# Expert matrices loaded and split in the last attention batch, and the rest of that batch set between the blocks of the first expert chunks

## The chip, the cores and the metric

The kernel runs on one core of a Trainium2 chip. The metric is the device time of one execution in microseconds; the kernel before took 1318.04 us (median of three runs).

## The reference

A transformer layer in float32, for 16 sequences of 512 tokens with 128 channels: latent attention with 16 heads and rotary parts, a residual and a layer norm, then a mixture of 16 experts (four chosen per token) with a shared expert, a residual and a layer norm.

```python
x = layernorm(x + attn(x))               # attn: 16 heads, causal softmax, out @ W_o
sg, su = xf @ shared_gate_w.T, xf @ shared_up_w.T
shared_out = silu(sg) * su @ shared_down_w.T
combine = ...                            # (S, E): sigmoid scores of the 4 chosen experts, normalised
g = einsum('sc,ech->esh', xf, gate_w)
u = einsum('sc,ech->esh', xf, up_w)
h = silu(g) * u
routed = einsum('esh,ehc->sc', h * combine.T[:, :, None], down_w)
x = layernorm(x + shared_out + routed)
```

## The kernel before

The kernel has two phases, and each of the five engines has its own hand-ordered program.

**Attention phase.** It works batch by batch (16 batches). `make_items` gives each item of work a place on one common axis: batch c starts at s = 40c, and each of its 40 score steps has an `exp` item there. `PLAN` sorts the items, and every engine walks through the same list (`attend`) and does its own part of each item: for an `exp`, TensorE makes 512 columns of scores (L1153), ScalarE takes the exponential (L702), and GpSimd zeroes the future entries after every fifth (L591). `max` items stand 23 places ahead: TensorE makes the scores once more (L1131) and VectorE takes the maxima (L883, L878). `rows` and `place` bring the maxima into the key stack; `pv` weights the values (L1170), `turn` transposes (L1176) and VectorE divides by the sums (L896, L898). Then come `turn_heads` (L1181), `project_out` (L1186), `norm` and `x1` on VectorE with a power on GpSimd (L905 to L922, L596), `turn_x1` (L1191) and `logits` (L1196), and six `route` items on VectorE (L928 to L976). Each batch leaves its normed rows, their transpose and the expert weights in memory.

Items of the last batch that fall behind its last `exp` are in two lists:

```python
MAIN = [item for at, _, item in PLAN if at < LAST]
AFTER = [item for at, _, item in PLAN if at >= LAST and item[0] != "route"]
AFTER_ROUTES = [item for at, _, item in PLAN if at >= LAST and item[0] == "route"]
```

`AFTER` holds `pv` of the last head group, `turn`, `turn_heads`, `project_out`, `norm`, `x1`, `turn_x1` and `logits`. PSUM banks 2 and 3 are scratch for such items, handed out by `scratch_table`.

**Expert phase.** It works in 16 chunks, one per batch. A chunk has six blocks of 128 hidden rows, two of the shared expert first. For a block TensorE makes gate and up, three matmuls each (high times high, high times low, low times high: L1206 to L1208), and, for the four routed blocks, spreads the expert weights with one more (L1235); ScalarE takes silu (L769) and the high part (L778), VectorE multiplies (L1003, L1007), GpSimd takes the low part (L605). The chunk before is projected down in between, three matmuls per block (L1242 to L1244), turned (L1251) and normed. At a chunk's end TensorE transposes the next chunk's expert weights (L1217), for which it waits until VectorE has weighted the third routed block. The function `chunk(c, q)` of each engine writes this order out.

Between the phases each engine does as follows. SyncE loads the gate and up matrices (L512) and the first chunk's inputs (L522, L523) when it has come through its list, since their room in `probs` is free only then. ScalarE takes the matrices' high parts (L749) and the first chunk's (L756), VectorE clears two tiles and takes the low parts (L982 to L984), and GpSimd makes the 0/1 matrix `picks` that spreads the weights (L620 to L625), which ScalarE rounds (L785). `AFTER` is done, and TensorE then waits for all of it before chunk 0. The routes follow, one after each block of chunk 0 from the second on, on VectorE alone.

## Time and profile before

| | |
|---|---|
| median of 3 runs | 1318.04 us (1315.55 to 1318.8) |
| the profiled execution's own time | 1306.79 us |
| its span, first to last instruction | 1305.1 us |
| busy: TensorE, VectorE, ScalarE, GpSimd | 1163.6, 1015.5, 708.8, 707.4 us |
| TensorE's mean granted clock, 1.0 is full speed | 0.975 |

The profiled execution is 0.9% shorter than the median. Its own time is 1.7 us more than its span. In the profile each engine's busy time is what its instructions took, without waits; an instruction's idle time before it names who ended the wait.

### The profile page before, as it was taken

How to read it: one execution, taken by the hardware profiler on the slowest of the kernel's cores; microseconds unless marked ns; L12 is line 12 of the kernel's file. 1: busy time of each engine (PE TensorE's matmuls, PEld its weight loads, DVE VectorE, ACT ScalarE, POOL GpSimd, SP SyncE). 2: the span in 40 equal slices, each digit the busy share in tenths (PEclk: the TensorE clock that was granted, in tenths of full speed). 3: DMA queues.
4: the chain of work that ended last, by engine and by line, in shares of the span. 5: the costliest groups of instructions: out<-in, count | busy, mean ns of one | idle time of the engine just before them, and what ended most of it. 6: DMA issues, size and time to landing. Idle time of an engine off the chain costs nothing.

```text
span 1305.1 us, 23121 instructions
## 1 busy us (share of the span) xinstructions
PE 1163.6 (89%) x7608; PEld 833.0 (64%) x7608; DVE 1015.5 (78%) x2649; ACT 708.8 (54%) x1249; POOL 707.4 (54%) x882
## 2 busy tenths in 40 slices
PE   3578999999899999999989999999999659999996
PEld 2256676666666666666666666666666347887885
DVE  5277789888888889898888888798878366777776
ACT  2125665656555555666555665556656435555553
POOL 4435555555546455555545565555553236677674
PEclk9789999999999999999999999999999869999999
DMA  2768777786777686777867776868761111122111
GB/s 62 161 174 177 181 165 194 168 195 182 158 185 166 168 186 181 175 187 165 194 160 192 186 154 179 189 175 180 183 157 48 51 55 44 51 59 68 51 51 49
DMA packets 111943, 186.17 MB, mean 143 GB/s; under 512 B 24432, under 2 KB 66768, under 8 KB 108752
## 3 DMA queue, kind: packets, MB, share of 16 engines
q1 hardware_dynamic: 106192, 158.47, 50.3%
q10 hardware_dynamic: 5632, 26.22, 8.0%
q8 instruction: 62, 1.02, 0.3%
q14 instruction: 57, 0.47, 0.1%
HBM read 44.63 MB, written 38.27 MB: 64 GB/s over the span
## 4 chain that ended last, share of the span: by engine, by line
PE 55%; DVE 24%; POOL 5%; ACT 4%; SPq 4%; issue 4%; DMA 3%; ACTq 0%; DVEq 0%; POOLq 0%
PE psum L1170 8%; PE psum L1131 6%; PE psum L1153 6%; DVE turned L864 6%; PE psum L1114 5%; DVE nm L883 5%; PE psum L1110 4%; SPq L485 3%; PE psum L1206 3%; PE psum L1208 3%; PE psum L1207 3%; DMA qs<-low 3%; PE psum L1135 2%; DVE nm L878 2%; POOL probs L591 2%
## 5 line engine op out<-in xcount | busy, mean ns | idle before, releaser
L702 ACT ACTIVATE probs<-psum 128x512 f32<-128x512 f32 x640 | 374.0, 595 | 242.8 <-PE psum L1153 171.0
L883 DVE TENSOR_REDUCE nm<-psum 128x1 f32<-128x512 f32 (+2 forms) x768 | 354.7, 505 | 51.7 <-PE psum L1135 50.0
L1153 PE MATMUL psum<-qs,ks 122*128 122x512 f32 (+3 forms) x1024 | 325.5, 379 | 8.2 <-ACT probs L702 7.8
L575 POOL TENSOR_TENSOR turned<-turned 128x512 f32<-128x512 f32 x128 | 163.4, 1276 | 294.3 <-DVE turned L864 294.0
L1131 PE MATMUL psum<-ks,qs 120*128 120x512 f32 (+3 forms) x1024 | 274.7, 331 | 39.2 <-DVE nm L883 22.4
L1131 PEld LDWEIGHTS psum<-ks,qs 120*128 120x128 f32 x1024 | 185.0, 193 | 72.7 <-DVE nm L883 30.5
L864 DVE TENSOR_TENSOR turned<-psum,table 128x1024 f32<-128x1024 f32 x128 | 156.6, 1223 | 74.9 <-PE psum L1114 28.5
L1153 PEld LDWEIGHTS psum<-qs,ks 122*128 122x128 f32 x1024 | 172.4, 194 | 50.2 <-issue 32.1
L580 POOL TENSOR_TENSOR low<-turned,high 128x1024 fp32r<-128x1024 f32 x64 | 151.7, 2370 | 91.2 <-ACT high L696 91.2
L591 POOL TENSOR_SCALAR_AFFINE_SELECT probs<-probs 128x256 f32<-128x256 f32 (+1 forms) x384 | 173.2, 482 | 0.0
L605 POOL TENSOR_TENSOR qs<-probs,ks 128x512 fp32r<-128x512 f32 x96 | 123.8, 1290 | 85.9 <-ACT ks L778 84.2
L1135 PE MATMUL psum<-maskb,identb 128*128 128x256 bf16 (+1 forms) x640 | 170.0, 266 | 0.0
L1170 PE MATMUL psum<-probs,va 128*32 128x512 f32 (+3 forms) x2048 | 152.8, 439 | 2.3 <-POOL probs L591 1.1
L1110 PE MATMUL psum<-xt,wkr 128*128 128x512 f32 x256 | 127.7, 622 | 21.4 <-DVE low L868 16.8
L1170 PEld LDWEIGHTS psum<-probs,va 128*32 128x32 f32 x2048 | 60.5, 110 | 86.6 <-issue 64.7
L696 ACT ACTIVATE high<-turned 128x1024 fp32r<-128x1024 f32 x64 | 67.7, 1057 | 66.8 <-POOL turned L575 66.7
L769 ACT ACTIVATE probs<-psum 128x512 f32<-128x512 f32 x96 | 56.9, 594 | 80.7 <-PE psum L1208 80.7
L1135 PEld LDWEIGHTS psum<-maskb,identb 128*128 128x128 bf16 x640 | 62.8, 98 | 57.6 <-issue 22.2
L878 DVE TENSOR_REDUCE nm<-psum 128x2 f32<-128x512 f32 x128 | 87.4, 683 | 9.8 <-PE psum L1135 9.7
L1003 DVE TENSOR_TENSOR probs<-psum,probs 128x512 f32<-128x512 f32 x96 | 66.2, 690 | 36.9 <-ACT probs L769 26.0
L1110 PEld LDWEIGHTS psum<-xt,wkr 128*128 128x128 f32 x256 | 45.1, 196 | 60.5 <-issue 31.7
L1206 PE MATMUL psum<-high,qs 128*128 128x512 f32 x192 | 79.1, 412 | 3.8 <-DVE probs L1003 2.1
(170 smaller groups left out, 1830.2 us busy)
## 6 DMA issues: line engine op xcount, KB each, us to landing
ks<-high SPq DMA_DIRECT2D x256, 128.0 KB, 2.6
qs<-high SPq DMA_DIRECT2D x256, 128.0 KB, 3.3
content_rows<-high SPq DMA_DIRECT2D x64, 256.0 KB, 2.8
ks<-low SPq DMA_DIRECT2D x128, 128.0 KB, 4.9
qs<-low SPq DMA_DIRECT2D x128, 128.0 KB, 3.4
qs<-content_rows ACTq DMA_DIRECT2D x64, 192.0 KB
ks<-content_rows ACTq DMA_DIRECT2D x64, 192.0 KB
content_rows<-low SPq DMA_DIRECT2D x32, 256.0 KB, 3.3
```

The lines of the kernel that those rows point to most:

```text
L575: pool.tensor_tensor(out=turned[:, k, 0, :], in0=turned[:, k, 0, :], in1=turned[:, k, 1, :], op=ALU.add).then_inc(s_rot, 1)
L580: pool.tensor_tensor(out=low[:, use % 2, :, :], in0=turned[:, :, 0, :], in1=high[:, use % 2, :, :].bitcast(f32), op=ALU.subtract).then_inc ...
L591: pool.affine_select(out=part, in_=part, compare_op=ALU.is_ge, fill=0.0, base=0, pattern=[[0, part.shape[1]], [1, P]], channel_multiplier= ...
L605: pool.tensor_tensor(out=hid_lo[q][CHUNK_ORDER[n]], in0=hid[n % HR], in1=hid_hi[q][CHUNK_ORDER[n]].bitcast(f32), op=ALU.subtract).then_inc ...
L702: act.activation(probs[:, (u // 2) % 2, PS * (u % 2) + k, :], psum[:, 4 + m % 2, :], ACT.Exp, scale=SCALE).then_inc(s_exp, 1)
L864: dve.tensor_tensor(turned[:, k, :, :], psum[:, 2:4, :], table[:, :, :], ALU.mult).then_inc(s_read2, 1)
L883: a = dve.tensor_reduce(nm[:, g % 2, qt, h:h + 1], psum[:, MAX_BANKS[(SB * c + m) % 3], c0:c0 + (qt + 1) * P], AX.X, ALU.max, negate=True)
L1110: a = pe.matmul(dst, wkr[:, d, blk, :, :, :].rearrange("p h d f -> p (h d f)"), xt[:, :], start=True, stop=True)
L1131: pe.matmul(psum[:, MAX_BANKS[(SB * c + m) % 3], c0:c0 + w], qs[0:STACK_ROWS, s, qt * P:qt * P + P], ks[0:STACK_ROWS, s, 0:w], start=n == ...
L1135: pe.matmul(diagonal, identb[:, :], maskb[:, 0:diagonal.shape[1], :], start=False, stop=True).then_inc(s_mx, 1)
L1153: a = pe.matmul(psum[:, 4 + m % 2, c0:c0 + w], ks[0:STACK_ROWS + 2, s, kt * P:kt * P + P], qs[0:STACK_ROWS + 2, s, kt * P:T], start=True, ...
L1170: a = pe.matmul(psum[SLOT * j:SLOT * j + SLOT, 7, kt * P:T], va[:, c % 2, kt, h * VW:h * VW + SLOT], probs[:, u % 2, at, c0:c0 + w], start ...
```

## The change

Six new items stand in the last batch, and they need other places in the chip's memory. The load of the matrices goes to `turned`, which is free after the last rotary pair, as does the first chunk's transposed input; its expert weights go to `kvn`, and `picks` to `xt`. PSUM bank 6, which held maxima, becomes a third scratch bank for what is left of the last batch. `pv` alone stays ahead of chunk 0. The other seven items of `AFTER` and the routes are put one by one behind the blocks of chunks 0, 1 and 2 (`left_over`).

```diff
+    s, c = SB * (B - 1), B - 1
+    put(s - 5, "load_matrices", c)
+    put(s + 3, "picks", c)
+    put(s + 6, "matrices_high", c)
+    put(s + 8, "matrices_low", c)
+    put(s + 10, "picks_high", c)
+    put(s + 12, "first_split", c)
...
-SCRATCH_BANKS = (2, 3)
+SCRATCH_BANKS = (2, 3, 6)
...
-            n = 0 if age[0] <= age[1] else 1
+            n = 2 if t >= len(MAIN) else 0 if age[0] <= age[1] else 1
...
+TAIL = AFTER[1:6] + [None] + AFTER[6:] + AFTER_ROUTES
+def left_over(c, n):
+    return [item for item in TAIL[HB * c + n:HB * c + n + 1] if item]
```

On SyncE the load is an item, and the down matrices are loaded ahead of what is left of the batch. On ScalarE, VectorE and GpSimd:

```diff
+                    elif kind == "load_matrices":
+                        after(sp, s_lo, pair_number(c, NB - 1) + 1)
+                        for dst, src in ((w_in[:, 0, :], gate), (w_in[:, 1, :], up), (w_in[:, 2, 0:HS], sgate), (w_in[:, 2, HS:], sup)):
+                            sp.dma_start(dst, src).then_inc(s_we, 16)
...
+                        sp.dma_start(xdt[0], x1t_dram[0]).then_inc(s_dxt[0], 16)
+                        sp.dma_start(cwd[0].rearrange("p n e -> p (n e)"), cw_dram[0]).then_inc(s_dxt[0], 16)
...
+                    elif kind == "matrices_high":
+                        act.wait_ge(s_we, 16 * 4)
+                        act.activation(w_hi, w_in, ACT.Copy).then_inc(s_wh, 1)
...
+                    elif kind == "matrices_low":
+                        for half in range(2):
+                            dve.wait_ge(s_mv[half], moved(NB * B - 2 + (NB * B + half) % 2))
+                        after(dve, s_exp, SB * c)
+                        dve.memset(picks_r.bitcast(f32), 0.0)
+                        dve.memset(qs[:, 2 * HPS + 6:2 * HPS + 8, :].bitcast(f32), 0.0).then_inc(s_clear, 1)
+                        dve.wait_ge(s_wh, 1)
+                        dve.tensor_tensor(w_lo, w_in, w_hi.bitcast(f32), ALU.subtract).then_inc(s_wl, 1)
...
+                    elif kind == "first_split":
+                        after(pool, s_xh, 1)
+                        pool.tensor_tensor(out=x_lo[0], in0=xdt[0], in1=x_hi[0].bitcast(f32), op=ALU.subtract).then_inc(s_xl, 1)
...
                         pool.tensor_tensor(out=hid_lo[q][CHUNK_ORDER[n]], in0=hid[n % HR],
                                            in1=hid_hi[q][CHUNK_ORDER[n]].bitcast(f32), op=ALU.subtract).then_inc(s_hl, 1)
+                        attend(left_over(c, n))
```

`attend(left_over(c, n))` stands at the end of a block in the same way on ScalarE, VectorE and TensorE. TensorE's waits:

```diff
                     elif kind == "down" and within(c, 1, B + 1):
                         if n == 0:
                             after(pe, s_wdl, 1)
+                            after(pe, s_read[2], SINGLES_MADE[2])
                             after(pe, s_yc, c - 1)
...
             chunk(-1, 1)
-            attend(AFTER)
-
-            pe.wait_ge(s_on, GROUPS * B)
+            attend(AFTER[:1])
+
             for n in range(2):
                 pe.wait_ge(s_read[n], SINGLES_MADE[n])
+            pe.wait_ge(s_read2, DOUBLES_MADE)
             pe.wait_ge(s_wl, 1)
-            pe.wait_ge(s_wh, 3)
+            pe.wait_ge(s_wh, 1)
```

**TensorE between the phases.** The order before, from the transposes of the first chunk's weights on, through the last `pv` to the first gate matmuls:

```order
L1217 MATMUL psum<-ident,probs 16x128 x4
L1170 MATMUL psum<-probs,va 32x512 x4
L1170 MATMUL psum<-probs,va 32x384 x4
L1170 MATMUL psum<-probs,va 32x256 x4
L1170 MATMUL psum<-probs,va 32x128 x4
L1176 MATMUL psum<-ident,x1t 128x128 x4
L1181 MATMUL psum<-ident,on 128x128 x4
L1186 MATMUL psum<-wo,x1t 128x128 x4
L1191 MATMUL psum<-ident,x 128x128 x4
L1196 MATMUL psum<-rw,x1t 128x16 x4
L1206 MATMUL psum<-high,qs 128x512
```

The same engine and place in the changed kernel, from the end of `pv` on (L1241 to L1243 are the gate and up matmuls, L1211 is `turn`, L1216 `turn_heads`):

```order
L1205 MATMUL psum<-probs,va 32x128 x4
L1241 MATMUL psum<-high,qs 128x512
L1242 MATMUL psum<-low,qs 128x512
L1243 MATMUL psum<-high,qs 128x512
L1241 MATMUL psum<-high,qs 128x512
L1242 MATMUL psum<-low,qs 128x512
L1243 MATMUL psum<-high,qs 128x512
L1211 MATMUL psum<-ident,x1t 128x128 x4
```

The five groups between `pv` and chunk 0 have moved behind blocks: `turn`, `turn_heads`, `project_out` behind blocks 0, 1 and 2 of chunk 0, `turn_x1` and `logits` behind blocks 0 and 1 of chunk 1.

**VectorE in the last batch.** Before, between the splitting of the third group's maxima and the residual of batch 14 (`nm<-psum` are maxima):

```order
L891 TENSOR_TENSOR nmx<-nm,nmx 128x4x4
L883 TENSOR_REDUCE nm<-psum 128x1 x5
L905 TENSOR_TENSOR xr<-psum,xr 128x512
L878 TENSOR_REDUCE nm<-psum 128x2
L911 BN_STATS st<-xr 128x6 x4
```

The same place now:

```order
L921 TENSOR_TENSOR nmx<-nm,nmx 128x4x4
L913 TENSOR_REDUCE nm<-psum 128x1 x2
L936 MEMSET high 128x512
L937 MEMSET qs 128x1024
L939 TENSOR_TENSOR qs<-turned,qs 128x1536
L913 TENSOR_REDUCE nm<-psum 128x1 x3
L944 TENSOR_TENSOR xr<-psum,xr 128x512
L908 TENSOR_REDUCE nm<-psum 128x2
```

Three instructions now stand in the middle of five reductions that empty the maxima's banks.

**ScalarE from chunk 0 into chunk 1.** Before, from the last silu of chunk 0 on (L778 high parts, L761 the next chunk's weights, L788 the down matrices):

```order
L769 ACTIVATE probs<-psum 128x512
L778 ACTIVATE ks<-probs 128x512 x2
L761 ACTIVATE qs<-psum 16x512
L788 ACTIVATE ks<-probs 128x768
L769 ACTIVATE probs<-psum 128x512 x2
L778 ACTIVATE ks<-probs 128x512
```

The same place now (L802 is silu, L811 a high part, L776 the copy of `turn_x1`, L780 the exponential of `logits`):

```order
L802 ACTIVATE probs<-psum 128x512
L811 ACTIVATE ks<-probs 128x512 x2
L794 ACTIVATE qs<-psum 16x512
L818 ACTIVATE ks<-probs 128x768
L802 ACTIVATE probs<-psum 128x512
L776 ACTIVATE x1t<-psum 128x512
L802 ACTIVATE probs<-psum 128x512
L811 ACTIVATE ks<-probs 128x512
L780 ACT_TABLE_LOAD
L780 ACTIVATE sc<-psum 128x64
L802 ACT_TABLE_LOAD
L802 ACTIVATE probs<-psum 128x512
```

The copy and the exponential have come in behind blocks 0 and 1, and with the exponential two table loads.

## Rows read from the trace of the kernel before

**Rows 1.** Busy time by stretch: TensorE, its weight loads, VectorE, ScalarE, GpSimd; clock, DMA share, GB/s.

```profile
993.30:1006.80 13.50, 13.50 (x120) 10.49 (x112) 10.89 (x34) 9.33 (x17) 4.51 (x11) 1.00 0.01 4
...
1027.70:1054.70 27.00, 10.34 (x64) 5.93 (x64) 8.33 (x21) 5.96 (x11) 5.44 (x9) 0.63 0.22 65
1054.70:1073.00 18.30, 11.91 (x40) 8.62 (x40) 13.36 (x29) 7.34 (x13) 6.36 (x5) 0.78 0.23 62
1073.00:1089.30 16.30, 15.21 (x63) 12.04 (x64) 11.30 (x30) 9.07 (x16) 10.61 (x8) 0.91 0.01 3
...
1103.60:1117.90 14.30, 14.30 (x68) 11.49 (x67) 10.80 (x27) 8.19 (x15) 9.91 (x9) 1.00 0.21 59
```

**Rows 2.** TensorE's timeline between the phases: start, us, instruction, idle time before and releaser.

```profile
1033.97 1.01 PE L1217 MATMUL psum<-ident,probs 128*16 128x128 f32 x4 [6.86 <-DMA probs<-weights_kept]
1034.91 4.04 PE L1170 MATMUL psum<-probs,va 128*32 128x512 f32 x32
...
1054.76 0.77 PE L1206 MATMUL psum<-high,qs 128*128 128x512 f32 x1 [1.73 <-ACT high L785]
1055.32 0.63 PE L1207 MATMUL psum<-low,qs 128*128 128x512 f32 x1
1055.74 0.63 PE L1208 MATMUL psum<-high,qs 128*128 128x512 f32 x1
...
1059.01 0.40 PE L1207 MATMUL psum<-low,qs 128*128 128x512 f32 x1
1059.25 0.40 PE L1208 MATMUL psum<-high,qs 128*128 128x512 f32 x1
...
1073.08 1.01 PE L1217 MATMUL psum<-ident,probs 128*16 128x128 f32 x4 [4.35 <-DVE probs L1007]
```

**Rows 3.** TensorE's timeline in the last batch.

```profile
997.47 0.48 PE L1153 MATMUL psum<-qs,ks 122*128 122x384 f32 x2
...
1002.07 2.36 PE L1170 MATMUL psum<-probs,va 128*32 128x512 f32 x32
```

**Rows 4.** VectorE's timeline: last batch, between the phases, and chunk 0.

```profile
997.63 2.13 DVE L883 TENSOR_REDUCE nm<-psum 128x1 f32<-128x384 f32 x5
...
1034.86 0.48 DVE L982 MEMSET high<- 128x512 f32 x1 [7.23 <-ACT qs L749]
1035.51 0.91 DVE L983 MEMSET qs<- 128x1024 f32 x1 [0.16 <-issue]
1036.34 1.75 DVE L984 TENSOR_TENSOR qs<-probs,qs 128x1536 fp32r<-128x1536 f32 x1
...
1047.29 1.86 DVE L922 TENSOR_SCALAR x<-xr,mv,rstd 128x128 f32<-128x128 f32 x4 [1.13 <-POOL rstd L596]
...
1070.24 1.24 DVE L956 TENSOR_TENSOR masked<-sbias,gmask 128x64 f32<-128x64 f32 x1
```

**Rows 5.** ScalarE's timeline: start of the kernel, and between the phases.

```profile
14.75 1.28 ACT L640 ACT_TABLE_LOAD   x1 [14.75 <-PE psum L1043]
16.04 1.08 ACT L640 ACTIVATE table<-psum 128x512 f32<-128x512 f32 x2
...
1033.11 1.49 ACT L749 ACTIVATE qs<-probs 128x1536 fp32r<-128x1536 f32 x1 [5.37 <-DMA probs<-in_sup]
1034.50 0.62 ACT L756 ACTIVATE high<-probs 128x512 fp32r<-128x512 f32 x1
...
1053.24 1.26 ACT L785 ACTIVATE high<-probs 16x512 fp32r<-16x512 f32 x2
1054.53 1.28 ACT L769 ACT_TABLE_LOAD   x1
```

**Rows 6.** GpSimd's timeline between the phases.

```profile
1028.03 1.35 POOL L591 TENSOR_SCALAR_AFFINE_SELECT probs<-probs 128x512 f32<-128x512 f32 x3
...
1046.24 1.01 POOL L596 TENSOR_TENSOR rstd<-ve,mhalf 128x4 f32<-128x4 f32 x1 [9.77 <-DVE ve L917]
...
1047.80 0.60 POOL L622 TENSOR_SCALAR_AFFINE_SELECT probs<-probs 16x512 f32<-16x512 f32 x1
1048.47 0.60 POOL L625 TENSOR_SCALAR_AFFINE_SELECT probs<-probs 16x512 f32<-16x512 f32 x1
```

**Rows 7.** Groups of instructions from 1054.7 to 1090: busy, mean ns, idle before.

```profile
L605 POOL TENSOR_TENSOR qs<-probs,ks 128x512 fp32r<-128x512 f32 x11 | 14.2, 1287 | 23.3 <-ACT ks L778 23.3
...
L1003 DVE TENSOR_TENSOR probs<-psum,probs 128x512 f32<-128x512 f32 x12 | 8.3, 691 | 14.3 <-PE psum L1208 9.9 <-ACT probs L769 4.2
```

More of the change, by code:

```diff
@@ L163 @@
 HB = FH // P
-ROUTING_AT = 1
 ROUTED = FE // P
@@ L327, in mla_moe_kernel @@
         s_xr = sem("residual_loaded")
-        s_made = [sem(f"scratch{k}_made") for k in range(2)]
-        s_read = [sem(f"scratch{k}_read") for k in range(2)]
+        s_made = [sem(f"scratch{k}_made") for k in range(3)]
+        s_read = [sem(f"scratch{k}_read") for k in range(3)]
         s_made2 = sem("both_scratch_made")
@@ L529, in chunk @@
                     sp.dma_start(out[c - 2].rearrange("(n p) d -> p n d", p=P), yd[q]).then_inc(s_out[q], 16)
-            chunk(-1, 1)
+            chunk(0, 0)
+            sp.wait_ge(s_pv, GROUPS * B)
+            for dst, src, n in ((wdn[:, 0:FE], down, ROUTED), (wdn[:, FE:], sdown, HB - ROUTED)):
+                sp.dma_start(dst.rearrange("p (k c) -> p k c", c=C), src.rearrange("(k p) c -> p k c", p=P)).then_inc(s_wd, 16)
             attend(AFTER)
@@ L534, in _ @@
             sp.wait_ge(s_keptt, 16 * B)
-            sp.wait_ge(s_pv, GROUPS * B)
-            for dst, src, n in ((wdn[:, 0:FE], down, ROUTED), (wdn[:, FE:], sdown, HB - ROUTED)):
-                sp.dma_start(dst.rearrange("p (k c) -> p k c", c=C), src.rearrange("(k p) c -> p k c", p=P)).then_inc(s_wd, 16)
-            chunk(0, 0)
             chunk(1, 1)
@@ L731, in attend @@
                         act.activation(ot[:, :], psum[:, 7, :], ACT.Copy).then_inc(s_oc, 1)
+                    elif kind == "matrices_high":
+                        act.wait_ge(s_we, 16 * 4)
+                        act.activation(w_hi, w_in, ACT.Copy).then_inc(s_wh, 1)
+                    elif kind == "picks_high":
+                        act.wait_ge(s_pick, 3)
+                        act.wait_ge(s_clear, 1)
+                        for row in (0, LOW):
+                            act.activation(picks_r[row:row + E, :], picks, ACT.Copy).then_inc(s_wh, 1)
+                    elif kind == "first_split":
+                        for half in range(2):
+                            act.wait_ge(s_mv[half], moved(NB * B - 2 + (NB * B + half) % 2))
+                        act.wait_ge(s_dxt[0], 32)
+                        act.activation(x_hi[0], xdt[0], ACT.Copy).then_inc(s_xh, 1)
                     elif kind == "turn_heads":
@@ L745, in _ @@
             attend(MAIN)
-            for q in range(2):
-                act.wait_ge(s_mv[q], moved(NB * B - 2 + (NB * B + q) % 2))
-            act.wait_ge(s_we, 16 * 4)
-            act.activation(w_hi, w_in, ACT.Copy).then_inc(s_wh, 1)
             def chunk(c, q):
                 for kind, n, block in CHUNK_ITEMS:
-                    if kind == "split" and within(c, -1, B - 1):
+                    if kind == "split" and within(c, 0, B - 1):
                         after(act, s_dxt[1 - q], 32 * count_of(c + 1))
@@ L778, in chunk @@
                             act.activation(hid_hi[q][done], hid[m % HR], ACT.Copy).then_inc(s_hh, 1)
+                        attend(left_over(c, n))
             chunk(-1, 1)
-            attend(AFTER)
-            act.wait_ge(s_pick, 3)
-            for row in (0, LOW):
-                act.activation(picks_r[row:row + E, :], picks, ACT.Copy).then_inc(s_wh, 1)
+            attend(AFTER[:1])
             chunk(0, 0)
```

68 lines of the change are left out of this document (35 added, 33 removed).

## Prediction

> **What bounds the kernel now.** I read the busy times by stretch first. In a settled expert chunk TensorE is busy for all of 14.30 us, and in the middle of the last batch for all of 13.50: there only TensorE's own work and what holds it up count. Between the last scores and chunk 0 it is otherwise: 27.0 us in which TensorE is busy for 10.3 at a mean clock of 0.63, and no other engine for more than 8.4. Chunk 0 takes 18.3 us for 40 matmuls, with VectorE busy for 13.4 [rows 1]. So the place to save is a chain of waits. TensorE's timeline names its links: 6.86 us until the first chunk's weights have landed, `pv` in 4.04 us where 2.36 is usual, the five groups of what is left of the batch, chunk 0 at 1054.76, and a last wait of 4.35 us for VectorE before the transposes at 1073.08 [rows 2, 3]. From 1089.3 on a chunk follows the other every 14.3 us, and nothing of the change touches chunks from the fourth on. The gain is therefore how much earlier the settled pace is reached, less what the last batch grows by.
>
> **What the last batch pays.** Into a stretch in which TensorE has no idle time [rows 1] come, on VectorE, two clears and the low parts, 0.48, 0.91 and 1.75, in sum 3.14 us [rows 4]; on ScalarE the matrices' high parts, `picks` and the first chunk, 1.49 + 1.26 + 0.62 = 3.4 us [rows 5]; on GpSimd 1.3 for the first chunk's low part [rows 7] and some 1.7 for `picks`, two pieces of 0.60 and an estimated 0.5 for the fill [rows 6]. Bounds: nothing, if all of it falls into other engines' slack; 3.14 + 3.4 = 6.5 if none does. I followed it through the timeline. TensorE may be two exponentials ahead: the 1.49 us on ScalarE make the scores at 997.47 [rows 3] wait some 0.6; `picks` and the first chunk find room in ScalarE's 4 us of idle time here (13.5 less 9.3) [rows 1]. VectorE's block stands in five reductions that took 2.13 us without a gap [rows 4], and behind it TensorE's next maxima find their bank unread: 0.9 more. VectorE has 2.6 us of idle time in the stretch (13.5 less 10.9) [rows 1], so of 3.14 about 2 are taken up and the fourth group's maxima come 2.5 late, of which TensorE has by then lost 1.5: 1.0 more. In all 0.6 + 0.9 + 1.0 = **2.5 us**. The loads themselves cost nothing: they are issued more than 10 us before ScalarE wants them, and before they were issued in the middle of the gap and ended at 1033.11 [rows 5]. What is queued behind them on SyncE is the store of weights and of batch 14's rows, which nobody waits for here.
>
> **What the gap becomes.** GpSimd masks the last exponentials at 1028.03 for 1.35 [rows 6], so `pv` can begin at about 1029.5, 2.5 later with the above, 1032.0; at full clock it takes 2.3. Let t = 0 be its end, **1034.3**. Chunk 0 began at 1054.76 [rows 2]: this is 20.5 us earlier. All that follows is what is given back.
>
> **Chunks 0 to 2, walked through.** Unit prices: a matmul every 0.235 us at full clock, 0.43 at half [rows 2], a group of four transposes 0.35 (14.30 less 58 matmuls, halved) [rows 1]; ScalarE 0.62 per 512 columns and 1.28 per table load [rows 5]; VectorE 0.69 per multiplication, GpSimd 1.29 per low part [rows 7], 1.01 for the power [rows 6], `x1` at most 1.86 [rows 4], 1.45 where GpSimd stands still beside it, an estimate. The handing over costs 0.1 to 0.15 each time.
>
> Chunk 0. The copy for `turn` and the table load end at 2.1, silu of block 0 at 2.7, its product at 3.5, then VectorE's two for `turn` at 4.05; `turn_heads` at 4.2 after 1.1 us of waiting. After that TensorE runs through blocks 2 to 5 until 11.7, with the projection between. VectorE has five left-over pieces, about 5 us, beside 6.9 of its own and weights the third routed block at 12.9; TensorE's transposes for chunk 1 end at 13.5. (Before, this took 18.3.)
>
> Chunk 1, the costly one. `x1` needs GpSimd's power, which stands behind the low part of block 4, which waits for ScalarE's high part, which waits for VectorE: 12.9, 13.6, 14.95, 15.95, and `x1` ends at 17.4. TensorE has had only block 0 to do, until 14.9: **2.65 idle**. ScalarE meanwhile has stood at the high part of block 5, whose product comes behind `x1`, until 18.9; high part, weights, down matrices, silu of block 0, copy of `turn_x1`: 21.7. TensorE, after block 1, waits for it from 19.3: **2.55 idle**. Then `logits`, and the down projection waits until ScalarE has loaded a table and taken the exponential, 24.4: **1.9 idle**. From 24.6 TensorE walks on and reaches the transposes for chunk 2 at 35.1. VectorE however has the first three routes in there. In chunk 0 before, VectorE was busy for 13.36 us, of which 8 multiplications make 5.5: the three routes took 7.8 [rows 1, 7], where the same add for `masked` took 1.24 us beside GpSimd's work [rows 4]. So the third block is weighted at 36.7, the transposes begin at 36.85: **1.75 idle**.
>
> Chunk 2. TensorE may do block 0 and must then turn chunk 0's result, which ScalarE copies behind chunk 1's last high part, and that waits for the third route: 42.35 instead of 38.7, **3.7 idle**. The last two routes, the norm and the output are on VectorE in this chunk, 3 us more than the 10.8 of a settled one [rows 1], and chunk 3's transposes begin at **56.7**, about 2 later than the matmuls alone need. Chunk 3 gives up a last 0.9.
>
> **The sum.** 1034.3 + 56.7 = 1091.0 against 1103.6 before [rows 1]: 12.6, less 0.9: **11.7 us**, or as a balance: chunk 0 begins 20.5 earlier and is 4.8 shorter, chunk 1 is 7.1 longer (23.4 against 16.3), chunk 2 by 5.6, chunk 3 by 0.9. The profiled execution of 1306.8 would become 1295.1. Its own level is 11 us under the median of the runs, 1318.04; I take the difference off the median: **1306.3**. What a measurement can tell from no change is about 0.3%, 4 us.
>
> **A rule against it.** A table load is followed at once by the next ScalarE instruction: load at 14.75 for 1.28, activation at 16.04; and one starts 0.03 after the instruction ahead [rows 5]. So I take 1.3 for a switch. The Trainium skill, "ScalarE: Activation LUTs", section "What ACT_TABLE_LOAD costs", counts a drain of about 1.38 us on top, 2.66 for each switch; the trace does not show it. By it the two added switches of chunk 1 would take 2.8 us more of ScalarE's time.
>
> **The rivals.**
> - *The waits are shorter than I walk them.* For: every one hangs on an order across three engines, and one link that comes 1 us early takes the next with it; without GpSimd beside them the routes need 1 us less each. If the routes cost 4.5 instead of 7.8 and half of the 8.85 us of waits in chunk 1 goes, it is 11.7 + 3.3 + 4.4 = 19.4: about 1298.6. Against: the low parts follow the products at once, so GpSimd is at work just when routes stand. Chance 0.20.
> - *The last batch takes all of it*, 6.5 instead of 2.5, and the waits of 2.65 and 3.7 are each followed by matmuls at the lower clock. After the wait of 4.35 chunk 1 had a mean clock of 0.91 over 16.3 us [rows 1, 2], so 3 us at half, half of them lost: 1.5, twice. 11.7 - 4 - 3 = 4.7, about 1313.3. Chance 0.15, for all between this and 1 us slower.
> - *The long switch.* The drain would stand between `logits` and the down projection, and again before the next silu: 2 x 1.38, and 11.7 - 2.8 = 8.9, 1309.1. The row of a load with no gap on either side speaks against it. Chance 0.05. It is the rule cited above.
> - *Slower: TensorE's clock stays at its lower level.* Between 1027.7 and 1054.7, with waits everywhere, it was 0.63, and chunk 0 began at half speed with 0.63 us per matmul; from 1059 on it was full [rows 1, 2]. If the waits of chunks 1 and 2 kept it at 1.2 GHz, their 116 matmuls take 0.2 us more each, 23; and if chunk 3 starts low too, 58 more, 12. Waits hide some 13 of it. Then 11.7 - 35 + 13 = -10: 1328. It decides from about 120 matmuls on that run low. Against: chunk 1 before followed a wait of 4.35 and its mean over 16 us was high again. Chance 0.05.
> - *The change does not do what it says*: the loads land late and ScalarE stands in the last batch. They would have to land more than 10 us later than they did. Chance under 0.01.
>
> **How the numbers follow.** Forecast 0.54 with its own range 1302 to 1311; shorter waits 0.20, around 1298; all of it taken 0.15, 1311 to 1319; long switch 0.05; clock 0.05. The range 1297 to 1314 leaves out a little of the second and third and the fifth. Faster by more than 4 us: forecast, shorter waits, the switch and a third of the third, 0.84; same 0.11; slower 0.05.
>
> **What would show it.** In the profile after: `pv` right behind the last scores, taking 2.4 us; the span from the last exponential to the first gate matmul under 8 us; TensorE waiting in chunk 1 for `x1`, for the copy of `turn_x1` and for the exponential of `logits`, and at chunk 2 for ScalarE's copy; the last batch 1 to 4 us longer; a settled chunk still 14.3. The prediction is wrong if these waits are not there, or if TensorE works through chunks 1 and 2 at a clock under 0.9.

## The result, and the profile after

The changed kernel takes **1304.1 us** (median of 4 runs, 1302.4 to 1306.0), the one before 1318.4 (4 runs, 1315.6 to 1318.9): ratio **0.9896, 95% interval 0.9875 to 0.9917**, 14.3 us less. The forecast was 1306.3, 11.7 less. A later measurement of the same pair gave 1301.4 (12 runs, 1297.7 to 1309.3) and 1314.0 (35 runs, 1303.2 to 1327.3): ratio 0.9923, interval 0.9895 to 0.9951; the run of 1327.3, at a lower clock, was a slow one and isn't in the ratio. That forecast and result agree says little about the steps, so I go to the traces.

The profiled execution of the changed kernel lasted 1305.98 us (span 1304.1). It can't be laid over the one of before by the clock on the wall: up to batch 14 the two programs are the same, yet the changed one is 4.4 us late there. I therefore count from a fixed point ahead of the change, the start of `pv` of group 2 of batch 14, to the transposes of the next chunk's expert weights (token transposes for short) that end chunk 4, the fifth; they stand for "the sixth chunk". This stretch is called the whole below, and its part from the first gate product on the chunks. In before these are at

```profile
978.34 1.06 PE L1170 MATMUL psum<-probs,va 128*32 128x512 f32 x8 [0.79 <-POOL probs L591]
...
1132.17 0.49 PE L1217 MATMUL psum<-ident,probs 128*16 128x128 f32 x3
```

and in the changed kernel at

```profile
982.73 0.64 PE L1205 MATMUL psum<-probs,va 128*32 128x512 f32 x4 [0.81 <-POOL probs L614]
...
1131.25 0.38 PE L1252 MATMUL psum<-ident,probs 128*16 128x128 f32 x2
```

153.8 us against 148.5: inside the stretch that the change touches, this execution gains **5.3 us**, not 11.7. Behind it both have 172.9 us to the end. The busy times by stretch, which answer to [rows 1], show where it went (columns as there; the stretches are: end of the last batch, the gap, chunks 0 to 4):

```profile
1010.00:1037.40 27.40, 23.20 (x164) 13.70 (x152) 13.46 (x58) 17.24 (x33) 9.44 (x22) 0.88 0.10 30
1037.40:1043.29 5.89, 4.20 (x37) 1.46 (x37) 1.10 (x4) 1.19 (x3) 1.49 (x4) 0.71 0.22 56
1043.29:1056.87 13.58, 11.41 (x61) 9.06 (x57) 8.38 (x21) 8.91 (x15) 6.38 (x5) 1.00 0.10 29
1056.87:1083.98 27.11, 18.15 (x74) 14.07 (x75) 13.98 (x29) 11.76 (x20) 11.68 (x9) 0.86 0.13 41
1083.98:1102.27 18.29, 15.74 (x67) 12.31 (x67) 16.31 (x51) 8.41 (x16) 9.94 (x8) 0.92 0.14 41
1102.27:1116.97 14.70, 14.31 (x66) 11.47 (x67) 11.20 (x27) 8.70 (x16) 9.82 (x8) 1.00 0.22 64
1116.97:1131.25 14.28, 14.28 (x67) 11.48 (x66) 10.77 (x27) 8.19 (x15) 9.91 (x9) 1.00 0.20 59
```

The gap of 27.0 us has shrunk to 5.9, chunk 0 from 18.3 to 13.6; chunk 1 has grown from 16.3 to 27.1 and chunk 2 to 18.3, with VectorE busy for 16.3 of it. TensorE's timeline (as [rows 2]) names the waits in the order of the walk: VectorE's third block, `x1`, the copy of `turn_x1`, the exponential of `logits` in front of the down projection; then half clock until 1073.1; and in chunk 2 VectorE again and ScalarE's copy:

```profile
1039.69 3.67 PE L1205 MATMUL psum<-probs,va 128*32 128x512 f32 x32 [0.99 <-POOL probs L614]
1043.29 0.50 PE L1241 MATMUL psum<-high,qs 128*128 128x512 f32 x1
...
1056.87 0.60 PE L1252 MATMUL psum<-ident,probs 128*16 128x128 f32 x4 [1.64 <-DVE probs L1040]
...
1061.03 0.63 PE L1226 MATMUL psum<-ident,x 128*128 128x128 f32 x4 [2.17 <-DVE x L961]
...
1065.18 1.04 PE L1231 MATMUL psum<-rw,x1t 128*128 128x16 f32 x8 [2.14 <-ACT x1t L776]
1067.91 0.76 PE L1280 MATMUL psum<-ks 128*128 128x512 f32 x1 [1.70 <-issue]
1068.48 0.63 PE L1281 MATMUL psum<-qs,ks 128*128 128x512 f32 x1
...
1083.98 1.01 PE L1252 MATMUL psum<-ident,kvn 128*16 128x128 f32 x4 [2.96 <-DVE probs L1040]
...
1088.79 0.66 PE L1289 MATMUL psum<-ident,probs 128*128 128x128 f32 x4 [1.55 <-ACT probs L798]
```

The last three output products (`pv`) of the last batch took 4.05, 3.60 and 3.67 us. Before, the first two of these took 2.36, as that of [rows 3]; the third, which there stands in the gap, took 4.04 [rows 2]. With a window laid on each, the clock was half for most of it, with hardly any idle time in them:

```profile
1010.00:1018.00 8.00, 6.42 (x52) 4.31 (x40) 6.76 (x19) 5.41 (x11) 4.97 (x10) 1.00 0.12 33
1018.30:1022.30 4.00, 4.00 (x33) 1.69 (x33) 0.00 (x0) 0.98 (x2) 0.00 (x0) 0.57 0.01 4
1022.30:1029.50 7.20, 5.65 (x36) 4.25 (x32) 1.80 (x6) 6.15 (x12) 2.98 (x8) 0.95 0.23 73
1029.59:1033.20 3.61, 3.61 (x34) 1.24 (x33) 3.07 (x21) 0.60 (x1) 0.00 (x0) 0.65 0.02 5
1039.69:1043.29 3.60, 3.60 (x33) 1.16 (x33) 0.40 (x1) 0.00 (x0) 0.00 (x0) 0.63 0.33 82
```

### The profile page after: what moved, and what is told of

It is laid out like the page before. It is cut to its first block, busy times and chain, and to the rows that moved or that the text cites. A ratio compares the mean times of both kernels' runs of the same rounds, so it can differ in the third digit from the quotient of the medians.

```text
span 1304.1 us, 23143 instructions
## 1 busy us (share of the span) xinstructions
PE 1166.7 (89%) x7608; PEld 832.5 (64%) x7608; DVE 1018.0 (78%) x2649; ACT 710.8 (55%) x1251; POOL 709.5 (54%) x882
## 4 chain that ended last, share of the span: by engine, by line
PE 49%; DVE 27%; SPq 6%; issue 5%; ACT 5%; DMA 5%; POOL 3%; ACTq 1%; DVEq 0%; POOLq 0%
PE psum L1205 7%; DVE turned L894 6%; PE psum L1166 6%; SPq L501 5%; DVE nm L913 5%; PE psum L1188 5%; PE psum L1149 5%; DMA qs<-low 4%; PE psum L1243 3%; PE psum L1241 3%; PE psum L1242 3%; PE psum L1145 2%; DVE nm L908 2%; PE psum L1170 2%; ACT high L721 2%
## 5 line engine op out<-in xcount | busy, mean ns | idle before, releaser
L1145 PE MATMUL psum<-xt,wkr 128*128 128x512 f32 x256 | 129.3, 629 | 21.5 <-DVE low L898 16.8
L802 ACT ACTIVATE probs<-psum 128x512 f32<-128x512 f32 x96 | 56.9, 593 | 73.7 <-PE psum L1243 73.5
L908 DVE TENSOR_REDUCE nm<-psum 128x2 f32<-128x512 f32 x128 | 87.3, 682 | 10.0 <-PE psum L1170 9.9
L1241 PE MATMUL psum<-high,qs 128*128 128x512 f32 x192 | 78.9, 411 | 0.0
```

The source lines that it names most:

```text
L1145: a = pe.matmul(dst, wkr[:, d, blk, :, :, :].rearrange("p h d f -> p (h d f)"), xt[:, :], start=True, stop=True)
```

## The experiments

Each profile was measured between the same fixed points; "to last scores" and "to first gate" count from the first of them. All columns are us and come from the starts of TensorE's rows as above; "ratio" is that of the timed runs to before on the same chip (6 to 12 runs each, before 11 to 35; in the changed kernel's first line 4 and 4).

```
kernel           to last   to first  first gate  whole    ratio to before
                 scores    gate      to sixth c.
before            48.8      76.4      77.4       153.8
before, again     48.7      76.7      77.4       154.0
changed           54.6      60.6      88.0       148.5    0.9896 (0.9875-0.9917)
changed, again    51.4      57.5      88.0       145.5    0.9923 (0.9895-0.9951)
loads only        51.4      70.7      77.1       147.7    0.9965 (0.9938-0.9992)
left-overs only   50.4      63.1      88.3       151.3    0.9964 (0.9942-0.9987)
spare products    52.2      56.9      90.7       147.6    0.9960 (0.9938-0.9983)
power first       54.6      60.5      89.6       150.0    0.9967 (0.9941-0.9992)
routes spread     51.4      57.6      87.3       144.9    0.9944 (0.9917-0.9970)
combined          52.3      56.9      86.3       143.2    0.9920 (0.9897-0.9944)
bank 7            51.4      57.4      87.6       145.0    0.9959 (0.9938-0.9979)
bank 7, all       52.3      56.9      86.0       142.9    0.9906 (0.9876-0.9936)
spare in chunks   54.3      61.1      89.4       150.5    0.9961 (0.9938-0.9983)
spaced            52.3      57.0      81.4       138.4    0.9846 (0.9806-0.9886)
```

The third column is the steadiest: 77.4, 77.4 and 77.1 where the left-overs stand ahead of chunk 0, 88.0 twice for the changed kernel. The executions themselves scatter far more: the start of `pv` of group 2 of batch 14, with the same program ahead of it, lies between 978.3 and 987.6 in the fourteen profiles. Differences of 1 to 3 us are therefore read here, and the timed ratios, whose intervals reach 3 us and more to each side, only bear out the larger ones.

**Before, once more.**

> The kernel of before, unchanged, profiled once more. Its first profile lasted 1306.79 us, 11.3 below its median of 1318.04, and in it TensorE ran its last batch at full clock (window 1006.80 to 1027.70 at 1.00), where the changed kernel's profile, near that kernel's median, shows 0.85 in the same stretch and output products of 3.6 us. If the first profile was simply an execution in which the clock stayed up, a second one near 1318 shows the last batch of before with its output products at 3.4 to 3.7 us as well, and the last batch did not lose them by the change. If the change lowered the clock there (the rival), the second profile again has 2.36 us for each, at whatever total.

Measured: 1310.97 us, span 1309.2. The output products inside the last batch took 2.36 us again (the last one, in the gap, 3.92), and the stretch 154.0 against 153.8. So the first profile of before was no special case inside the stretch: of the 4.1 us between the two spans all but 0.2 lie ahead of the fixed point. It does not settle what lowered the clock in the changed kernel's profile: before kept it in both, but at 1311 us neither was the execution near 1318 that the expectation asked for.

**The loads alone.**

```diff
-TAIL = AFTER[1:6] + [None] + AFTER[6:] + AFTER_ROUTES
+TAIL = [None] + AFTER_ROUTES
...
-            attend(AFTER[:1])
+            attend(AFTER)
```

(the second on each of the four engines, ahead of chunk 0)

> Half of the change: the matrices are loaded and split in the last batch, but everything left of that batch comes ahead of the first expert chunk, as before. The walk's theory: the 20 us between the last output product and the first gate product shrink only by what the loads and splits held, since turn_y, the x1 transposes, the logits and the routes still stand there. GpSimd, VectorE and ScalarE are free for them, so chunk 0 starts 4 to 8 us earlier, the last batch takes 2 to 6 more, and the total gains 1 to 5 us against before (1313 to 1317 by the medians). Rival, that the early loads are the whole gain: 10 us or more of the 14.3 stay.

**The left-overs alone.**

```diff
-    put(s - 5, "load_matrices", c)
-    put(s + 3, "picks", c)
-    put(s + 6, "matrices_high", c)
-    put(s + 8, "matrices_low", c)
+    put(s + 39.1, "load_matrices", c)
+    put(s + 39.2, "picks", c)
+    put(s + 39.6, "matrices_high", c)
+    put(s + 39.7, "matrices_low", c)
...
```

> The other half: the matrices are loaded and split after the last score product, as before, and only the left-overs stand between the blocks of the first chunks. The last batch then takes what it took before. By the walk the first gate product waits for loads and splits, some 6.9 us of DMA and then 4 to 6 of ScalarE and VectorE, and the waits in chunks 1 and 2 stay as they are: a gain of 5 to 12 us against before. Rival, that the left-overs between blocks cost as much as they save (their waits add up to 12 us in the changed kernel): no gain, within 2 us of before.

Measured: 0.9965 (4.6 us) and 0.9964 (4.7), in the stretch 6.2 and 2.6 us. The loads alone gain what I gave them by the ratio, and a little more in the stretch. The left-overs alone stay under the 5 to 12 us expected; 1.7 of what their stretch lacks is one output product at half clock (4.06 us) in this profile. The left-overs, with the loads made, bring the first gate product forward from 70.7 to 57.5 us and lengthen the chunks from 77.1 to 88.0: 13.1 gained, 10.9 given back. More than four fifths of what the left-overs gain comes back as waits in chunks 1 and 2.

**The clock in the last batch.**

```diff
+                        if c == B - 1 and m >= 18:
+                            if m == 18:
+                                after(pe, s_mxr, SB * B)
+                            pe.matmul(psum[:, 0, 0:256], ks[0:STACK_ROWS + 2, s, kt * P:kt * P + P],
+                                      qs[0:STACK_ROWS + 2, s, 0:256], start=True, stop=True)
```

> The changed kernel with one additional 256-column product behind each of the last score steps of the last batch, whose result nobody reads (work added, outputs the same). Theory, that the granted clock fell because TensorE had idled between the score products: the clock of 1015 to 1038 rises from 0.85 towards 1.0, the output products come back from 3.6 to about 2.4 us, and the total falls by 2 to 5 us against the changed kernel (ratio to before about 0.986). Rival, that the output products are slow because of what they wait for or read and not because of the clock, or that the clock falls for another reason: the products stay at 3.4 us or more, and the extra ones cost 22 x 0.11 to 0.21 = 2 to 5 us, or nothing where ScalarE sets the pace of the batch.

Measured: the output products at full clock, all three; the windows laid on them:

```profile
1016.59:1018.90 2.31, 2.31 (x33) 0.96 (x33) 0.00 (x0) 0.60 (x1) 0.00 (x0) 1.00 0.02 7
...
1026.35:1028.70 2.35, 2.35 (x34) 1.00 (x33) 2.08 (x14) 0.58 (x1) 0.00 (x0) 1.00 0.03 7
1035.29:1037.58 2.29, 2.29 (x33) 0.94 (x33) 0.40 (x1) 0.00 (x0) 0.00 (x0) 1.00 0.51 129
```

The clock theory holds: it is not what the products read or wait for. The last of them, behind a wait, took 3.6 us or more in all ten profiles without these spare products and 2.4 in all four with them. Of the other two, both fell to half clock in three of the ten profiles (the changed kernel, power first, spare in chunks), the second alone in one (left-overs only), and none in the four with spare products; four in ten against none in four could be chance, the last product's ten against none isn't. The left-overs alone have the last batch of before up to and beyond that place, so the early loads aren't needed for the clock to fall; whether they make it likelier stays open. In time it is 0.7 to 3.7 us at the first gate product, with the 0.9 that the spare products add to the last batch already off. But the chunks took 2.7 more in this profile, and the ratio shows no gain. VectorE's output norm fell beside GpSimd's operations in chunk 2 (last section: 3.65 us, 2.74 in the changed kernel, 1.34 undisturbed), which is 0.9 of it. The clock took more: it was 0.83 in chunk 2 and 0.89 in chunk 3, against 0.92 and 1.00 in the changed kernel, and some eleven 512-column products ran there at 0.43 instead of 0.235 us, against three. Chunk 3, in which TensorE waited for nothing, shows that part alone:

```profile
1098.35:1114.02 15.67, 15.67 (x67) 12.73 (x68) 11.20 (x27) 8.72 (x16) 9.81 (x8) 0.89 0.21 61
```

**The changed kernel, once more.**

> The changed kernel, unaltered, timed beside the variants. The first measurement gave 0.9896 to before, 14 us. Between fixed points of the traces the change is worth far less: from the output product of group 2 of batch 14 to the token transposes of the sixth expert chunk before takes 153.8 and 154.0 us in its two profiles, the changed kernel 148.5. Theory: that 5.4 us is the whole effect, so the ratio here is 0.994 to 0.998. Rival: the two kernels differ elsewhere too (start, batches), and the ratio is again 0.990.

Measured: 0.9923, between the two. This execution had the full clock in the last batch, and the stretch is 145.5 us: **8.4 less than before**, of which 3.0 had been lost to the clock in the first profile. The interval, 6.4 to 13.8 us on 1314, holds the 8.4.

**The power first.** GpSimd's `attend(left_over(c, n))` moves ahead of the low part in its block.

> In the changed kernel GpSimd's power for the last batch's norm stands behind the low part of the next chunk's hidden activations (1.28 us); here it stands ahead of it. By the walk x1 comes 1 to 3 us earlier, TensorE's wait of 2.17 us before turn_x1 goes and the one before the logits shrinks or stays: 1 to 3 us less between the first gate product and the sixth chunk (88.0 us before this edit). Rival, that another chain (the VectorE blocks and norm statistics) holds x1 just as late: the wait stays above 1.5 us and nothing is gained.

Measured: the chunks take 89.6 us, 1.6 more, ratio 0.9967. TensorE's wait for `x1` fell from 2.17 to 0.98 and chunk 1 was 1.8 us shorter; but chunk 2 was 2.4 longer and chunk 3 1.0: as in the run with spare products, VectorE's output norm fell beside GpSimd's operations there, up to 1.36 us a piece where 0.34 is usual, and the clock was again 0.83 and 0.89. The wait was rightly read; what it gave came back one chunk later.

**The routes at every second block.**

```diff
-TAIL = AFTER[1:6] + [None] + AFTER[6:] + AFTER_ROUTES
+TAIL = AFTER[1:6] + [None] + AFTER[6:] + [item for route in AFTER_ROUTES for item in (route, None)]
...
-            attend(AFTER_ROUTES)
-            sp.wait_ge(s_keptw, 16 * B)
             for c in range(2, B + 2):
                 chunk(c, c % 2)
+                if c == 3:
+                    attend(AFTER_ROUTES)
+                    sp.wait_ge(s_keptw, 16 * B)
```

> The six routing steps of the last batch stand at every second block of chunks 1 to 3 instead of every block of chunks 1 and 2 (the load that needs their result is waited for later on SyncE). VectorE ends TensorE's waits at the third chunk's transposes (2.96 us) and at the fourth's (1.00), and chunk 2 lasts 18.3 us. If the routing steps on VectorE make these waits, chunks 1 to 3 become 2 to 4 us shorter together. Rival, that the delay comes from the earlier waits and the low clock behind them and is only seen on VectorE: under 1 us.

**All three.**

> The spare products of the earlier run, the power first and the routes spread, all in one. The gains concern different waits: clock of the last batch's output products (3 to 4 us at the first gate product), x1 (1 to 3), routes (2 to 4). If they add, from the group-2 output product of batch 14 to the sixth chunk 148.5 us becomes 139 to 143, and the time is 5 to 9 us below the changed kernel's. Rival, seen in the run with spare products (3.7 us won at the first gate product, 2.8 lost again by the sixth chunk): what is won ahead is lost to waits in chunks 2 and 3, and under 3 us remain.

Measured: the routes alone 87.3 us for the chunks, 0.7 less: chunk 1 became 3.1 shorter, chunk 2 1.9 longer and chunk 3 0.5. The combination 86.3 and 143.2 in all, ratio 0.9920 where the changed kernel has 0.9923. Against its undisturbed profile (145.5) 2.3 us are won, against the 148.5 that the expectation starts from 5.3. The rivals' figures were right for the undisturbed level: what is taken out of one place comes back in the next.

**Another bank, and the chain spaced.**

```diff
-SCRATCH_BANKS = (2, 3, 6)
+SCRATCH_BANKS = (2, 3, 7)
...
-TAIL = AFTER[1:6] + [None] + AFTER[6:] + AFTER_ROUTES
+TAIL = AFTER[1:6] + [None, None, AFTER[6], None, AFTER[7]] + AFTER_ROUTES
```

TensorE's wait for the bank moves from the first down product to the first `turn_y`, and SyncE's stores of `x1` and its transpose behind `chunk(1, 1)`, that of the weights behind chunk 3. The second kernel adds the spread routes and the spare products.

> The changed kernel with its left-overs in PSUM bank 7 instead of 6 (so that the first down product need not wait for ScalarE's exponential) and the chain spaced: turn_x1 two blocks after x1, the logits two blocks after turn_x1, the routes behind them. In the changed kernel TensorE waits 2.16, 2.13 and 1.70 us at these three places and then runs some 12 products at half clock (2.4 us). If waits behind each other are what the left-overs cost, first gate product to sixth chunk falls from 88.0 us to 80 to 83, and the time is 5 to 8 us below the changed kernel's. Rival, that VectorE, ScalarE and GpSimd simply have that much more work in these chunks and TensorE waits for them elsewhere: 86 us or more.

> The same with the routes at every second block and the spare products in the last batch (work added, outputs the same). If both had added what they did in their own runs (0.7 us in the chunks, 0.7 to 3.7 us in the last batch), the stretch from the group-2 output product of batch 14 to the sixth chunk comes to 134 to 139 us, where the changed kernel has 145.5 to 148.5, and the ratio to before to 0.982 to 0.988. Rival, as in the run above: 143 us as in the combined kernel, ratio 0.992.

Measured: 87.6 and 86.0 us for the chunks; the rivals were right. All three waits that the edit aims at are gone, and the stretch has hardly moved (145.0 and 142.9; the timed ratio of the first, 0.9959, is rather worse than the changed kernel's). This is TensorE in the second kernel, where two others stand in their place:

```profile
1056.48 0.60 PE L1258 MATMUL psum<-ident,probs 128*16 128x128 f32 x4 [1.63 <-DVE probs L1041]
1061.14 0.50 PE L1247 MATMUL psum<-high,qs 128*128 128x512 f32 x1 [1.98 <-DVE probs L1037]
1065.64 0.79 PE L1285 MATMUL psum<-ks 128*128 128x512 f32 x1 [3.09 <-POOL qs L656]
```

and VectorE, which is what they wait for in the end:

```profile
1055.64 0.69 DVE L1041 TENSOR_TENSOR probs<-psum,probs 128x512 f32<-128x512 f32 x1
1059.38 1.11 DVE L962 TENSOR_SCALAR x<-xr,mv,rstd 128x128 f32<-128x128 f32 x4 [3.04 <-POOL rstd L633]
1060.41 0.68 DVE L1037 TENSOR_TENSOR probs<-psum,probs 128x512 f32<-128x512 f32 x1
```

VectorE stands for 3.04 us at `x1`, waiting for GpSimd's power, while the product of the next hidden block (L1037) is ready behind it. The wait of 2.17 us on TensorE in the changed kernel was only the visible end of this one: there VectorE waits just as long:

```profile
1059.76 1.12 DVE L961 TENSOR_SCALAR x<-xr,mv,rstd 128x128 f32<-128x128 f32 x4 [3.04 <-POOL rstd L632]
```

**TensorE kept busy in its waits.** 9 spare products ahead of `turn_x1`, 8 ahead of `logits`, 6 ahead of the first down product, 10 ahead of chunk 2's transposes; the fifth place that the expectation names was left out. The 8 came to stand behind the wait for the bank and not ahead of it.

> The changed kernel with spare 512-column products, whose result nobody reads, ahead of five waits of TensorE in chunks 1 and 2 (9, 8, 6, 10 and 5 of them, 0.23 us each at full clock, a little less than each wait; work added, outputs the same). TensorE then waits for the same results but does not idle. If its idling lowers the granted clock behind the waits (0.63 from 1060 to 1065 us), the clock stays at 1.0 through chunks 1 and 2 and the products there take 0.23 us each: 2 to 4 us less from first gate product to sixth chunk (88.0). Rival, that the low clock costs nothing, being hidden behind VectorE and ScalarE: within 1 us, or longer by the products themselves.

Measured: 89.4 us, 1.4 more.

```profile
1057.31 2.22 PE L1084 MATMUL psum<-high,qs 128*128 128x512 f32 x9
...
1063.71 3.61 PE L1084 MATMUL psum<-high,qs 128*128 128x512 f32 x8 [2.12 <-ACT x1t L776]
1067.12 1.08 PE L1239 MATMUL psum<-rw,x1t 128*128 128x16 f32 x8
1068.04 1.61 PE L1084 MATMUL psum<-high,qs 128*128 128x512 f32 x6
1069.89 0.47 PE L1292 MATMUL psum<-ks 128*128 128x512 f32 x1 [0.24 <-issue]
1070.20 0.40 PE L1293 MATMUL psum<-qs,ks 128*128 128x512 f32 x1
```

The 9 hid the wait for `x1` and cost nothing; the 8, at half clock and behind a wait of 2.12, cost 3.6 us; behind them the down products ran at full clock, 0.40 a row instead of 0.63. So spare products raise the clock here too, but at this place they cost more than the 2.4 us that they save. It says nothing on what 8 products ahead of the wait would have done.

**VectorE's order and load.**

```diff
-TAIL = AFTER[1:6] + [None] + AFTER[6:] + AFTER_ROUTES
+TAIL = AFTER[1:5] + [None, AFTER[5], None, AFTER[6], None, AFTER[7]] + [item for route in AFTER_ROUTES for item in (None, route, None)]
```

with bank 7, the spare products of the last batch, and SyncE's store of the weights behind chunk 5.

> The kernel of the run with bank 7, spread routes and spare products, with x1 one block later on VectorE (turn_x1 and the logits stay where they were) and the routes at every third block of chunks 1 to 4. In that run VectorE itself stood still for 3.04 us in front of x1, waiting for GpSimd's power, with the products of the hidden block queued behind it; TensorE then waited 1.98 us for that block and 3.09 for the down matrices' low part, also late, and VectorE was busy 16.6 of the 19.0 us of chunk 2. If VectorE's order is what the left-overs cost, these waits fall below 1 us together with the clock's drop behind them: first gate product to sixth chunk 78 to 82 us instead of 86.0, the stretch from group 2 of batch 14 to the sixth chunk 135 to 139 us, and the ratio to before 0.986 to 0.990. Rival, as in every variant so far: the work comes back as waits elsewhere, 85 us or more, ratio 0.991 to 0.992.

Measured: **1295.4 us** (1290.7 to 1300.4, 6 runs) against 1313.0, ratio **0.9846, interval 0.9806 to 0.9886**; the chunks 81.4 us, the stretch 138.4. By the ratios to before it beats the changed kernel too (0.9896 and 0.9923), though the first of those intervals (from 0.9875) overlaps this one (to 0.9886); in the stretch it is 7 to 10 us shorter. Chunks 0 to 4 of its profile:

```profile
1040.28:1053.85 13.57, 11.41 (x61) 9.06 (x58) 8.53 (x22) 8.91 (x15) 6.39 (x5) 1.00 0.16 42
1053.85:1075.83 21.98, 18.12 (x75) 14.41 (x76) 9.99 (x16) 11.70 (x20) 10.21 (x8) 0.84 0.14 42
1075.83:1091.77 15.94, 14.53 (x67) 11.49 (x68) 14.52 (x39) 8.29 (x16) 10.60 (x10) 1.00 0.15 44
1091.77:1106.98 15.21, 14.54 (x66) 11.38 (x67) 14.60 (x39) 8.40 (x16) 9.99 (x9) 1.00 0.19 54
1106.98:1121.71 14.73, 14.34 (x67) 11.49 (x67) 12.89 (x40) 8.71 (x16) 10.68 (x9) 1.00 0.23 65
```

and its one long wait left in chunk 1:

```profile
1060.80 1.09 PE L1232 MATMUL psum<-ident,x 128*128 128x128 f32 x4 [3.59 <-DVE x L962]
```

Against the run with bank 7 and everything else the same, chunk 1 is 1.1 us shorter (`x1` no longer ahead of a block's products) and chunk 2 3.1 (VectorE busy for 14.5 us in it instead of 16.6), chunk 3 0.5; chunk 4 is the same. So of these 4.6 us the larger part is VectorE's load in chunk 2, the smaller the place of `x1`. The edit makes both changes at once, and this split is read from the chunks. For the load three kernels with the same `turn_x1` and `logits` bear it out: with all six routes in the stretch of chunk 2 (bank 7) it lasts 21.5 us, with three (bank 7, all) 19.0, with two (spaced) 15.9:

```profile
1081.13:1102.64 21.51, 15.09 (x66) 11.14 (x67) 20.48 (x64) 8.51 (x16) 11.42 (x10) 0.98 0.11 32
```

```profile
1079.51:1098.54 19.03, 15.04 (x67) 11.27 (x68) 16.63 (x48) 8.40 (x16) 10.64 (x10) 1.00 0.12 37
```

The part on `x1` of the expectation failed: its waits did not fall below 1 us, nor did the low clock behind them go (0.84 in chunk 1). The power moved with `x1`, so VectorE stands for 3.04 us in front of it as before, only behind the products of block 5 and no longer ahead of them:

```profile
1058.07 2.59 DVE L962 TENSOR_SCALAR x<-xr,mv,rstd 128x128 f32<-128x128 f32 x4 [3.04 <-POOL rstd L633]
```

Chunk 1 still takes 22.0 us where before has 16.3. What the left-overs cost there no variant has taken away.

## Why the prediction was right, and by which steps it wasn't

The sign, the timed size and the order of the waits hold: the time is inside the range and 2.2 us under the forecast, 0.2%. The sum of 11.7 us does not hold in the traces, which show 8.4 and 5.3, and two of the prediction's own signs of being wrong came: `pv` took 3.7 and 3.9 us instead of 2.4, and TensorE's clock over chunks 1 and 2 together was 0.89 in both profiles, just under 0.9. By its steps, against the second profile of the changed kernel, which had no disturbance in the last batch (t counts, as in the walk, from the end of `pv`, here the first gate product):

- **The last batch, +2.5.** Measured +2.6 to the last scores. Behind VectorE's block TensorE waits 0.81 us for `nm` and 0.88 for the fourth group's `nmx`, forecast 0.9 and 1.0. The third term, 0.6 for scores behind ScalarE, came to 0.3; 0.4 more is lost ahead of the block, at VectorE's maxima while GpSimd makes `picks`, which no term held. The sum is right by these two making up for each other. In the first profile it was +5.8: the other 3.3 are output products at half clock, which no term held.
- **The start of `pv`, 2.5 later.** 53.7 us from the fixed point in forecast and measurement. **"At full clock it takes 2.3"** failed: 3.6 and 3.8 to the first gate product. This is the first mis-sized term, 1.5 us. The rows spoke for it: the `pv` behind waits took 4.04 in before [rows 2], and the wait for GpSimd's masks was in the walk.
- **Chunk 0.** `turn_heads` waits 0.52 (1.1), the transposes end at t = 13.9 (13.5). Right.
- **Chunk 1.** `x1` 2.16 (2.65), the copy 2.13 (2.55), the exponential 1.70 (1.9; its row names no releaser, but it ends 0.1 us behind the exponential, and with bank 7 it is gone): down projection at t = 24.6 in both. From there the walk had all matmuls at full clock; twelve took 0.43, the second mis-sized term, **2.4 us**, of which the nine ahead of the next silu (1.8) hold up VectorE. Behind them comes a third: the table load that leads back to silu began only when its gate product was made, and its 1.28 us stand on the path (rows below). The walk's 36.7 comes out only with this load hidden: 24.6, nine matmuls 2.1, silu 0.6, three blocks' products 4.1, and the two routes that stand between them 5.2, in sum 36.6. (The two routes took 5.6; the third comes behind the third block.) The transposes wait 2.88 (1.75) and begin at 40.7, forecast 36.85.
- **Chunk 2.** `turn_y` waits 1.47 instead of 3.7: late TensorE finds ScalarE's copy almost made. So 2 us of what chunk 1 lost come back. Chunk 3's transposes at 59.0, forecast 56.7; at the sixth chunk the whole is 1.8 us late.
- **The sum.** 11.7, less 1.5 and 1.8: 8.4, which is what the second profile shows (its first gate product 19.0 earlier, the chunks 10.6 longer), and 5.4 with the clock's fall in the first.
- **"I take the difference off the median."** The medians differ by 14.3 and, in the later measurement, 12.6; the ratios' intervals are 11 to 16 and 6 to 14 us. The first profile of before stood 11 us under its median, that of the changed kernel 2 over its own. So part of the agreement with 1304.1 is luck. Where before loses 2 to 6 us more than the stretch shows isn't settled: over its 98 later timed runs its mean clock was 0.970, in its two profiles 0.975 and 0.974, so its usual execution is slower than either that was profiled. Output products at half clock in its last batch, as the left-overs alone had one, would be part of it; no profile of before caught them. Nor is the timed ratio a fine measure of the stretch: over the twelve pairs in the table the two gains differ by 8.4 us in the first measurement and by up to 5 in the others, either way.

The rivals: *all of it taken* was nearest in its mechanism, with both its parts (last batch and low clock behind waits) seen but smaller; *shorter waits* did not come, their sum in chunk 1 is 8.97 us in the first profile against 8.85 walked. *The clock stays low* was seen for some 12 matmuls at a time and never for a whole chunk. *The long switch* is refuted: ScalarE's rows in chunk 1,

```profile
1066.30 1.28 ACT L780 ACT_TABLE_LOAD   x1 [0.26 <-PE psum L1231]
1067.59 0.22 ACT L780 ACTIVATE sc<-psum 128x64 f32<-128x64 f32 x1
1072.17 1.28 ACT L802 ACT_TABLE_LOAD   x1 [4.36 <-PE psum L1243]
1073.47 0.60 ACT L802 ACTIVATE probs<-psum 128x512 f32<-128x512 f32 x1
```

have the activation 0.01 and 0.02 us behind a load of 1.28, and the loads start within 0.3 us of what releases them. The second load begins only with the gate product that the silu needs, although ScalarE had been idle for 4.36 us. It isn't always so: in before the load at 1054.53 starts 0.03 us behind the instruction ahead [rows 5], and its silu waits 0.61 us longer for TensorE, until 1056.41.

## What to carry to other kernels

When a serial tail is laid between the blocks of a busy loop, its price is set by the in-order engine that serves both: count that engine's load chunk by chunk, and put no instruction that waits for a third engine ahead of work that TensorE needs. Left-overs that nobody needs soon belong as far apart as their consumer allows; every third block, with `x1` one block later, won 4.6 us where every second block mostly moved the waits. Even so, 4.0 us more than before remained in the chunks. And compare two traces from a fixed point ahead of the change: here 4.4 us between them had arisen ahead of it.

## What the runs showed of the hardware

- **TensorE's clock can fall to 1.2 GHz behind short waits.** In the changed kernel it was 1.00 from 1010 to 1018 with TensorE busy for 6.42 of 8.00 us and no wait over 0.88; the `pv` behind it ran at 0.57, itself without a gap. The same instructions kept 1.00 in the next profile, so what decides isn't shown. The Trainium skill, "TensorE: Matmul & The Clock Gate", Part 1, puts the low clock down to idling. The spare products agree with it: the last `pv`, slow in ten profiles of ten without them, ran at full clock in four of four.
- **VectorE's small operations stretch beside GpSimd.** Four of 128x128 that take 334 ns each took up to 1356 when three of GpSimd's stood back to back beside them. Durations are min/median/max, first with and then without GpSimd alongside (spare products in the last batch; loads only):

```profile
L1062 DVE TENSOR_SCALAR xn<-turned,mv,rstd x4: 334/1098/1356, 1093.2 to 1095.6; 128x128 f32<-128x128 f32 x4
```

```profile
L1062 DVE TENSOR_SCALAR xn<-turned,mv,rstd x4: 334/336/567, 1099.3 to 1100.3; 128x128 f32<-128x128 f32 x4
```

  The Trainium skill, "GPSIMD Engine Reference", section "1. Specifications", says that the two share their way into SBUF for certain VectorE instructions; the rows agree and give it a size, 2.3 us in chunk 2; VectorE's products that read PSUM stay at 0.69 beside the same operations. The routes stretch in the same way (in the changed kernel two operations on 128x16 took 1.15 and 1.18 us beside GpSimd's low part, the like of them 0.17 just ahead). With the clock, it took back what two of the experiments had won.
